# Two attention blocks on eight cores: other tiles transposed by DMA at both ends, inverses spread 32 rows outermost, every low part on VectorE

**Trace summary.** The page is one execution under the profiler, slowest core; times in us unless marked ns, Lnnn a source line. Parts: engine busy times, 40 slices in busy tenths (PEclk is TensorE's granted clock), DMA queues, the critical chain, the costliest instruction groups (busy, mean ns, idle before and its releaser), DMA issues.

```text
span 281.9 us, 3933 instructions; the slowest of 8 cores (277.2 to 281.9 us)
## 1 busy us (share of the span) xinstructions
PE 257.1 (91%) x1305; PEld 213.3 (76%) x1305; DVE 213.9 (76%) x413; ACT 178.3 (63%) x316; POOL 161.9 (57%) x162
## 2 busy tenths in 40 slices
PE   7999999798779998999899998999899999958494
PEld 6988878686668887888788887888788888846373
DVE  2579995767887898789878988789777877754453
ACT  1238974475659776787768785977687776653310
POOL 3408051249586958596768858694869272915110
PEclk9999999999999999999999999999999999997959
DMA  6700024447554883589246945595448953985200
GB/s 157 216 0 3 0 61 144 115 114 162 123 188 106 188 205 110 135 196 239 85 169 143 222 92 199 120 246 129 187 103 206 197 174 115 245 208 152 87 37 37
DMA packets 66564, 39.58 MB, mean 140 GB/s; under 512 B 59120, under 2 KB 60656, under 8 KB 66544
## 3 DMA queue, kind: packets, MB, share of 16 engines
q1 hardware_dynamic: 66544, 39.33, 54.8%
HBM read 6.82 MB, written 17.83 MB: 87 GB/s over the span
## 4 chain that ended last, share of the span: by engine, by line
PE 35%; DVE 19%; DMA 15%; POOL 11%; SPq 8%; issue 7%; ACT 3%; POOLq 0%; DVEq 0%; ACTq 0%
SPq L528 7%; DMA scale<-inverses 6%; DVE ps_scores L1316 6%; DMA planes<-halves 5%; PE ps_out L937 5%; POOL halves L630 5%; PE ps_out L939 4%; PE ps_out L938 4%; PE ps_scores L1021 4%; DMA inverses<-inv_rows 4%; PE ps_scores L1022 4%; PE ps_scores L1024 4%; PE ps_scores L910 3%; DVE probs_t_low L1355 3%; POOL image L660 3%
## 5 line engine op out<-in xcount | busy, mean ns | idle before, releaser
L1316 DVE CUSTOM_DVE_ANT_0 ps_scores<-ps_scores,row_term 128x1024 f32<-128x1024 f32 x62 | 76.2, 1229 | 20.4 <-PE ps_scores L1024 19.9
L843 ACT ACTIVATE probs<-ps_scores,neg_max 128x1024 f32<-128x1024 f32 x62 | 69.2, 1117 | 28.2 <-DVE neg_max L1316 28.1
L937 PE MATMUL ps_out<-probs_t_high,v_high 128*128 128x512 f32 x124 | 55.0, 443 | 15.7 <-DVE scaled L1376 9.1
L630 POOL COPY halves<-probs 128x2048 uint16<-128x2048 uint16 x28 | 52.9, 1890 | 22.4 <-ACT probs L843 22.3
L824 ACT ACTIVATE probs_t_high<-ps_trans 128x512 fp32r<-128x512 f32 x54 | 32.2, 596 | 35.8 <-PE ps_trans L1058 35.8
L1021 PE MATMUL ps_scores<-hn_s_high,g_high 128*128 128x512 f32 x122 | 50.1, 411 | 0.0
L939 PE MATMUL ps_out<-probs_t_high,v_low 128*128 128x512 f32 x124 | 49.8, 401 | 0.0
L938 PE MATMUL ps_out<-probs_t_low,v_high 128*128 128x512 f32 x124 | 49.5, 399 | 0.0
L1022 PE MATMUL ps_scores<-hn_s_low,g_high 128*128 128x512 f32 x122 | 48.0, 393 | 0.0
L637 POOL TENSOR_TENSOR probs_t_low<-probs,probs_t_high 128x512 fp32r<-128x512 f32 x27 | 34.6, 1282 | 20.0 <-ACT probs_t_high L818 20.0
L1348 DVE TENSOR_TENSOR probs_t_low<-ps_trans,probs_t_high 128x512 fp32r<-128x512 f32 x54 | 36.8, 682 | 8.1 <-ACT probs_t_high L824 8.1
(11 more groups left out here) (159 smaller groups left out, 373.2 us busy)
## 6 DMA issues: line engine op xcount, KB each, us to landing
planes<-halves SPq DMA_DIRECT2D x28, 512.0 KB, 4.6
scale<-inverses SPq DMA_DIRECT2D x8, 512.0 KB
image<-in_x SPq DMA_DIRECT2D x3, 512.0 KB, 8.1
out<-image SPq DMA_DIRECT2D x3, 512.0 KB, 6.8
inverses<-inv_rows SPq DMA_DIRECT2D x8, 128.0 KB
image<-in_x SPq DMA_DIRECT2D x2, 256.0 KB, 3.5
w_raw<-in_weights SPq DMA_DIRECT2D x4, 128.0 KB, 5.6
out<-image SPq DMA_DIRECT2D x2, 256.0 KB, 2.0
```

Source lines behind the costliest of these rows:

```text
L630: pool.tensor_copy(halves[n % PLANES][:, :, :], probs[b % 2][:, tile, :].bitcast(U16) .rearrange("p (k h) -> p h k", h=2)).then_inc(halves ...
L843: act.activation(probs[parity][:, tile, :], scores_banks(a, tile)[:, :], ACT.Exp, scale=-1.0, bias=neg_max[parity][:, tile:tile + 1], accu ...
L937: pe.matmul(ps, stationary[HIGH], moving[HIGH], start=start, stop=False)
L1316: dve.tensor_tensor_reduce(out=banks[:, :], in0=banks[:, :], in1=row_term[parity][:, tile:tile + 1].broadcast_to([P, N]), scale=-1.0, scal ...
```

**Timings so far.**

| what | value |
|---|---|
| median of two runs | 282.53 us (281.57 to 283.5) |
| the profiled execution, its own time | 283.67 us |
| its span on the slowest core, 4 | 281.9 us |
| spans of the eight cores | 277.2 to 281.9 us |
| mean granted clock of TensorE | 0.979 to 0.982 |
| busy: TensorE, VectorE, ScalarE, GpSimd | 257.1, 213.9, 178.3, 161.9 us |
| DMA of a core | 39.58 MB, 140 GB/s in the mean |

**Reference program.**

```python
hn = group_norm(x, gamma, beta)            # 32 groups in block 0, 8 in block 1
q, k, v = Wq hn + bq, Wk hn + bk, Wv hn + bv   # [C=128, N=1024]
attn = softmax(q^T k * C**-0.5, axis=-1)   # [1024, 1024]
x = x + Wo (v attn^T) + bo
```

**Patch.** Three things. (1) The number of tiles by DMA in each half depends on the work: `FIRST_MOVED` (0, 2) for work 0 (tiles 4 and 5), `MOVED` (2, 2) for works 1 to 6, `LAST_MOVED` (2, 0) for work 7 (tiles 0 and 1). GpSimd copies tiles 4 and 5 of work 0 at the end of its opening, ahead of the copies for work 1; SyncE writes and fetches them before the inverses of work 0. In the last step TensorE transposes quarters 4 to 7 (eight transposes each) one slot after another from slot 1 on, ahead of their products, into the banks of `ps_scores` and `ps_trans`. SyncE's store stands after write 1 instead of after write 4. (2) `spread_inverses` names the 32 rows as the outermost dimension and repeats each four times within. (3) `BY_POOL` is empty: VectorE makes all low parts.

```diff
-MOVED_FROM = 1
-MOVED_OF_HALF = (2, 2)
-MOVED = sum(MOVED_OF_HALF)
-BY_POOL = (1, 3, 5, 7)
+FIRST_MOVED, MOVED, LAST_MOVED = (0, 2), (2, 2), (2, 0)
+LAST_ORDER = (0, 1, 4, 2, 5, 3, 6, 7)
+BY_POOL = ()
...
 def moved_in(b, half):
-    return MOVED_OF_HALF[half] if b >= MOVED_FROM else 0
+    return (FIRST_MOVED if b == 0 else LAST_MOVED if b == STEPS - 1 else MOVED)[half]
...
         def trans_bank(b, quarter, i=0):
-            bank_ = i if b < MOVED_FROM else quarter % 2
-            width = HALF if b < MOVED_FROM else 2 * P * (4 - moved_in(b, quarter // 4))
-            return ps_trans[:, bank_ * HALF:bank_ * HALF + width]
+            if moved_in(b, quarter // 4):
+                at = quarter % 2 * HALF
+                return ps_trans[:, at:at + 2 * P * (4 - moved_in(b, quarter // 4))]
+            banks = [*ps_scores, ps_trans][(quarter - 4) % 3] if b == STEPS - 1 else ps_trans
+            return banks[:, i * HALF:(i + 1) * HALF]
...
-                sp.dma_start(scale[b % 2][:, :], inverses[b:b + 1].broadcast_to([P // BLOCK, BLOCK, N])) \
+                rows = inverses[b].rearrange("j (s n) -> j s n", s=1).broadcast_to([BLOCK, P // BLOCK, N])
+                sp.dma_start(scale[b % 2][:, :], rows) \
                     .then_inc(scale_loaded[b % 2], 16)
-            for b in range(MOVED_FROM, STEPS):
-                write_inverses(b - 1)
-                spread_inverses(b - 1)
-                for i, tile in enumerate(MOVED_TILES):
+            for b in range(STEPS):
+                if b > 0:
+                    write_inverses(b - 1)
+                    spread_inverses(b - 1)
+                tiles = moved_tiles(b)
+                for i, tile in enumerate(tiles):
                     write_halves(b, tile)
-                    if i == 2 and b >= IMAGES + 2:
+                    if i == 1 and b >= IMAGES + 2:
                         store(b - IMAGES - 2)
...
                 low_hn(1, 1)
+                for tile in moved_tiles(0):
+                    halve(0, tile)
                 halve(1, 0)
                 halve(1, 1)
...
                 halve_if(0)
-                low_moved(a - 1, 1)
                 halve_if(1)
-                low_moved(a - 1, 3)
...
-                    if turn_in(a, slot):
+                    if turn_in(a, slot) and (now or slot < 4):
                         transposes(*turn_in(a, slot))
                     if product_in(a, slot):
                         products(*product_in(a, slot))
+                    if not now and 0 < slot < 5:
+                        transposes(a - 1, slot + 3)
```

More of the change, by code:

```diff
@@ L373, in turn, with quarters_before, filled_through @@
             return TILES * b + quarter
-        def filled_through(b, quarter, i=1):
-            return 2 * turn(b, quarter) + i + 1 if b < MOVED_FROM else \
-                2 * turn(MOVED_FROM, 0) + turn(b - MOVED_FROM, quarter) + 1
+        def quarters_before(b, quarter):
+            return [(c, q) for c in range(b + 1) for q in range(TILES) if (c, q) < (b, quarter)]
+        def filled_through(b, quarter, i=0):
+            order = LAST_ORDER if b == STEPS - 1 else range(TILES)
+            before = quarters_before(b, 0) + [(b, q) for q in order[:order.index(quarter)]]
+            return len([1 for c, q in before for part in (0, 1) if part == 0 or not moved_in(c, q // 4)]) + i + 1
         def moved_tile(b, tile):
-            return MOVED * (b - MOVED_FROM) + MOVED_TILES.index(tile)
+            return sum(len(moved_tiles(c)) for c in range(b)) + moved_tiles(b).index(tile)
         def first(m):
@@ L711, in halve_if, with low_if @@
                 def halve_if(tile):
-                    if now and tile in MOVED_TILES:
+                    if now and tile in moved_tiles(a):
                         halve(a, tile)
+                def low_if(quarter):
+                    if low_by_pool(a - 1, quarter):
+                        low_moved(a - 1, quarter)
                 if a == 1:
-                    halve_if(2)
                     statistics()
+                    low_if(5)
                     normalised(a + 1, after.source, 0)
                     normalised(a + 1, after.source, 1)
+                    low_if(7)
                     halve_if(4)
@@ L1030, in transposes_half @@
                 if i == 0 and of_keys == 0:
-                    pe.wait_ge(exp_done, 6 if half == 0 else TILES)
-                if quarter > 0:
-                    pe.wait_ge(trans_emptied, emptied_through(b, quarter - 1) - 1 + i)
+                    pe.wait_ge(exp_done, 6 if (b, half) == (0, 0) else TILES * b + 4 * half + 4)
+                if b < STEPS - 1 or quarter > 5:
+                    wait(pe, trans_emptied, emptied_before_quarter(b, 4) + i + 1 if (b, quarter) == (STEPS - 1, 7) else
+                         bank_emptied(b, quarter, i))
                 key = (2 * of_keys + i) * P
@@ L1040, in transposes @@
             def transposes(b, quarter):
-                if b < MOVED_FROM:
+                half, of_keys = quarter // 4, quarter % 4
+                if not moved_in(b, half):
                     transposes_half(b, quarter, 0)
@@ L1045, in transposes @@
                     return
-                half, of_keys = quarter // 4, quarter % 4
                 if of_keys == 0:
                     pe.wait_ge(exp_done, TILES * b + 4 * half + 4)
[L1049 to L1053, removed]
+                pe.wait_ge(trans_emptied, bank_emptied(b, quarter, quarter % 2))
                 bank_ = by_keys(trans_bank(b, quarter))
@@ L1071, in products @@
                 for i in range(2):
-                    if b < MOVED_FROM:
+                    if not moved_in(b, quarter // 4):
                         pe.wait_ge(trans_emptied, emptied_through(b, quarter) - 1 + i)
@@ L1359, in low_probs @@
             def low_probs(b, quarter):
-                if b >= MOVED_FROM:
+                if moved_in(b, quarter // 4):
                     low_others(b, quarter)
```

57 lines of the change are left out of this document (30 added, 27 removed).

**Outcome.** Run time went down by 7.3%.

The changed kernel takes 261.84 us in the median of eleven runs (261.26 to 264.41), the kernel before 282.07 (ten runs): a ratio of 0.927, with an interval of 0.924 to 0.931. The gain is 20.2 us where 16.5 were forecast; the time lies at the low end of the range. The profiled execution took 261.68 us; its cores span 258.3 to 260.0 us, at a granted clock of 0.999 to 1.000 in the mean (0.979 to 0.982 before).

What follows compares the result with a forecast made beforehand. Three limits: a transfer in the opening, TensorE with one stall per step, transfers at the end. Opening 3.0, steps 1.8 + 1.3, end 10.7 were summed to 16.8 us off 283.67: 266.9, or 266 in the median; range 261 to 274.

Steps and rivals of the forecast that it cites:

- The end, 10.7 us: Step a = 8: tiles 4 and 5 off the DMA replace two waits by 16 transposes; gain 10.7 us.
- The spread, 4.0 us: Spread of the inverses: 16 instead of 4 DMA engines, 4.0 us instead of 7.21; bounds 3.0 and 7.21.
- The opening, 3.0 us: Opening: product (0,4) 1.95 us earlier plus about 1.0 us from fewer transposes; together 3.0 us.
- The 1.0 us for the transposes of step 0: Quarters 4 to 7 of block 0: 4 transposes fewer each, 0.45 us of TensorE; about 1.0 us survives.
- the 1.95 us of the earlier product: Opening: product (0,4) starts at 49.75 instead of 51.69, 1.95 us earlier.
- The steps, 1.8 + 1.3 us: Low parts on VectorE: period 30.05 to 29.7; a = 2 gains 1.8 us, the later steps together 1.3.
- the signs named for it: Steps: period 29.5 to 30, VectorE busy over 28 us, TensorE waiting for `scaled` or a low part, none for GpSimd.
- the wait for `v`: Each step: VectorE waits 0.5 us for slot 2's `v`, made by ScalarE after a later exponential; 29.2 becomes 29.7.
- Covers: VectorE's port waits under GpSimd: quarters 2, 4, 5, 6 at 0.95, 0.5, 0.85, 0.85; 3.1 us per step, upper bound 36.9.
- the copy comes first: Rival, steps: GpSimd's copy of tile 0 precedes quarter 1's low part; period 30.1 to 30.6, 270 us; chance 0.14.
- The lower clock: Rival, end: matmuls run at the lower clock level, costing 1.5 to 3 us, 269 us; chance 0.08.
- VectorE as the bound: Rival, steps: low parts of all eight quarters under GpSimd's operations; period 33.2 eats the gain, 34.2 gives 288; chance 0.05.

Runs made afterwards that it cites:

- the copy first: Changed kernel with GpSimd's copy of tile 0 ahead of `rstd`: in every step 265.95 us, ratio 0.943; only from a = 3 on 261.94 us, 0.929.
- the kernel with five tiles: Changed kernel with three instead of two tiles of the first half by DMA in works 1 to 6: 267.03 us, ratio 0.949.
- the old spread: Changed kernel with the old form of the spread of the inverses (4 copies outermost): 272.67 us, ratio 0.963.
- both old: Changed kernel with the old spread and the last step's moved tiles and transpose order of before: 281.7 us, ratio 0.996.
- the new spread alone: Kernel before with the new form of the spread and nothing else: 275.34 us, ratio 0.977.

**Why the prediction was right or wrong, step by step.**

- *The end, 10.7 us.* 10.5 on core 4, 11.6 in the median of the cores. The walk through products and transposes held: product (7,0) waited 0.94 instead of 1.85 us, (7,4) not at all, the clock did not fall, and ScalarE's and VectorE's thin margins were enough. What it did not say is how the gain splits. Taking tiles 4 and 5 away is worth 2.7 us once the spread is fast, the spread 1.1 once the tiles are away, both together 9.7; each added alone brings 7.0 and 8.6.
- *The spread, 4.0 us.* Measured 3.9 in the median (3.5 to 5.4), from 7.2 to 11. By the rule cited for the number of engines (the Trainium skill, DMA: Bandwidth & Descriptors, Why a DMA increments its semaphore by 16 and not by 1) this was expected, and the trace agrees: the same bytes land as fast as a tile, and the DMA share with a spread alone in flight is 0.62 and 0.80 where it was 0.24. (The stretch of the earlier trace rows was not the spread alone: the tiles' writes of 229.26 were in flight until 239.19. The share of 0.25 read from it was right all the same.) The forecast of what an unimproved spread would cost in the opening, 1 us later than before, was too small: 10 to 12 took 5.3 us more than before.
- *The opening, 3.0 us.* 3.3 on the core that was read, but 1.8 in the median. Core 4's own opening had been longer (14.5 against 13.0 us), since its spread took 11.05 us where core 0's took 9.62. The 1.0 us for the transposes of step 0 is 1.3 in the runs; the 1.95 us of the earlier product was a matter of that core. Two terms of the walk ran over on core 0: the fetches held SyncE 6.6 us instead of 5.0, and the spread took 5.43 instead of 4.0.
- *The steps, 1.8 + 1.3 us: the term that was mis-sized.* Measured 5.4. The period went to 29.15, not 29.7, and the signs named for it (29.5 to 30, VectorE busy over 28 us) did not come. Of the 0.55, 0.5 was put down to the wait for `v`, and that is 0.4 on VectorE but never reached TensorE; and the port took 2.0 instead of 3.1 us. I had let VectorE bound the step at 26.15 + 3.1 + 0.5; its busy time is 27.93 with these waits in it, so TensorE is the bound but for 0.25 us. It meets VectorE ahead of product (·,4), not product 0, and the runs with the copy first, where this wait is gone, have a period of 28.92; the forecast had 28.85 for TensorE alone. In the recorded sum the gains of steps a = 3 to 5 and the loss of a = 7 make 1.0; the 1.3 comes only with the 0.35 of a = 6, which it does not list.
- *Covers.* Quarters 2, 5 and 6 met what I had laid beside them, at 0.72, 0.62 and 0.62 for 0.95, 0.85 and 0.85; quarter 4 slipped behind the low part of `hn`. A walk at a slower period puts the instructions at other distances, and it erred to the slow side. Of the exclusion (the Trainium skill, SBUF — State Buffer, SBUF: two separate sides), the trace shows the mechanism again, and not the worst case: three low parts cost 2.0 us together. The forecast put 36.9 to four moved operations there; 36.9 counts eight covers.
- *The rivals.* That the copy comes first did not happen. Where it was forced, the wait went from quarter 2 to quarter 1 at nearly the same size (0.6 for 0.7 us) and cost the steps nothing. It cost 4 us all the same, in step a = 2, where the copy meets quarter 0's low part and TensorE waits for it (1.6 us more), and on some cores the lower clock came behind: the price was near, its place was not. The lower clock did not come at the end. VectorE as the bound came true in the kernel with five tiles.
- *The median.* 20.2 us against 16.5: the steps 2.3 us more than forecast, the end 0.9 more, the opening 1.2 less, 18.8 in all by the table's medians over the cores. The rest lies in how far the cores drift apart, since the time is the slowest core's. In the median of the 31 runs of the kernel before that stand beside the experiments the slowest core is 2.9 us above the median core, in the eleven of the changed kernel 1.1. Late starts are part of it (three cores of the profile of before); how much is theirs was not tested.

**What to carry to other kernels.**

Edits that shorten the same chain don't add: of what together was 9.7 us, each brought 7 and 8.6 when added alone, and cost only 1.1 and 2.7 when taken away alone. So undo a pair as a pair before one of them is called worthless. A moved transfer is paid by what queues behind it; two tiles moved into the opening cost 6 us or brought 1.3, according to how fast the next transfer in the same queue was. When two engines lock each other out, the order of their instructions counts beside their sum: look first for the one instruction whose lateness holds a chain.

**What the runs showed of the hardware.**

**A core can start at half pace while its record says full clock.** Twelve transposes of the setup, core 4 and core 0 of the profile of before:

```profile
11.31 2.91 PE L910 MATMUL ps_scores<-identity 128*128 128x128 f32 x12
```

```profile
8.96 1.58 PE L910 MATMUL ps_scores<-identity 128*128 128x128 f32 x12
```

The granted clock is shown as 1.00 in both stretches. From 6.2 to about 14 us core 4's matmuls took 1.5 to 2 times as long, and it stayed some 4 us behind. The profiles of the old spread (cores 0, 6), of both old (core 0), of the new spread alone (core 7) and of the copy first (core 1) have such cores too, so no part of the change decides it. What does, no run here shows.

**The same idleness lets the clock fall on one core and not on another.** With the copy first TensorE waits 2.89 to 2.93 us in a = 2 on every core. By the stretch from 70 to 74 us the granted clock is 0.50 to 0.80 on cores 1, 2, 3, 5 and 7 and 1.00 on cores 0, 4 and 6.

**The lock takes small operations too.** `gain`, 128 x 1 from two tiles of SBUF, needs 0.15 us alone and took 1.24 us under GpSimd's low part (138.51, in the run with the low parts back on GpSimd). And it works both ways. In the changed kernel quarter 5's low part was asked for at 142.74 under GpSimd's operation of 142.19 to 143.49 and ended at 144.04, 0.55 us behind it, though GpSimd's copy followed at 143.58: VectorE got its turn in between, and the copy took 2.21 us instead of 1.89.
